# Router constants made once, semaphores cleared in the next stage, and three remainders on VectorE

**Profiler page.** The page is one execution under the profiler, slowest core; times in us unless marked ns, Lnnn a source line. Parts: engine busy times, 40 slices in busy tenths (PEclk is TensorE's granted clock), DMA queues, the critical chain, the costliest instruction groups (busy, mean ns, idle before and its releaser), DMA issues. The chain is left out here.

```text
span 2078.0 us, 49417 instructions
## 1 busy us (share of the span) xinstructions
PE 1859.4 (89%) x14556; PEld 1575.9 (76%) x14557; DVE 1185.6 (57%) x2863; ACT 837.3 (40%) x1757; POOL 761.3 (37%) x1292
## 2 busy tenths in 40 slices
PE   5999996769999999999976899999559979999997
PEld 4888884658888888888864677777447768888886
DVE  4788785965333333333335788887566655444443
ACT  2667665612222222222213666666432234222222
POOL 4877874013333333232321232332233323333333
PEclk9999998579999999999997999999779999999999
DMA  6511110201111111111114612111112223333332
GB/s 211 192 45 38 38 46 27 81 18 29 26 30 25 30 25 28 27 28 28 25 28 155 222 61 63 53 61 54 47 41 74 75 61 50 55 50 56 52 54 38
DMA packets 116454, 122.09 MB, mean 59 GB/s; under 512 B 21568, under 2 KB 105536, under 8 KB 116384
## 3 DMA queue, kind: packets, MB, share of 16 engines
q1 hardware_dynamic: 90224, 85.85, 13.2%
q0 software_dynamic: 26160, 35.34, 10.4%
HBM read 64.12 MB, written 48.63 MB: 54 GB/s over the span
## 5 line engine op out<-in xcount | busy, mean ns | idle before, releaser
L56 DVE TENSOR_TENSOR f0r_hT_low<-bank,f0r_hT_high 128x512 fp32r<-128x512 f32 x134 | 92.7, 692 | 324.6 <-ACT f0r_hT_high L1524 324.6
L1514 ACT ACTIVATE f0r_sg<-bank 128x512 f32<-128x512 f32 x134 | 80.2, 599 | 479.0 <-PE bank L1439 479.0
L732 ACT COPY a_weightsT<-bank 128x512 f32<-128x512 f32 x256 | 148.2, 592 | 108.8 <-PE bank L898 105.8
L1439 PE MATMUL bank<-high,f0r_xT_high 128*128 x536 | 180.7, 418 | 9.2 <-issue 8.6
L1439 PE MATMUL bank<-low,f0r_xT_high 128*128 x536 | 167.7, 394 | 0.0
L1439 PE MATMUL bank<-high,f0r_xT_low 128*128 x536 | 166.9, 392 | 0.0
L727 ACT ACTIVATE a_scores<-a_scores 128x512 f32<-128x512 f32 x256 | 161.0, 641 | 10.0 <-POOL a_scores L393 9.8
L898 PE MATMUL bank<-ident,a_scores 128*128 128x128 f32 x1024 | 155.4, 280 | 0.7 <-ACT a_kT L716 0.4
L393 POOL TENSOR_TENSOR a_scores<-a_scores,a_mx 128x512 f32<-128x512 f32 x128 | 131.9, 1041 | 46.4 <-DVE a_mx L514 46.2
L1514 ACT ACTIVATE f1r_sg<-bank 128x512 f32<-128x512 f32 x71 | 42.4, 598 | 247.7 <-PE bank L1439 247.7
L898 PEld LDWEIGHTS bank<-ident,a_scores 128*128 128x128 f32 x1024 | 116.4, 144 | 24.0 <-issue 20.6
(11 more groups left out here) (276 smaller groups left out, 4762.2 us busy)
## 6 DMA issues: line engine op xcount, KB each, us to landing
f1r_xin<-slots_in SPq DMA_DIRECT2D x71, 128.0 KB, 2.0
slots_in<-a_zeros SPq DMA_DIRECT2D x32, 258.0 KB, 2.7
a_ctxT<-ctx SPq DMA_DIRECT2D x64, 128.0 KB, 2.1
raw<-L_ffn_w SPq DMA_DIRECT2D x2, 4096.0 KB, 15.5
X<-a_xw SPq DMA_DIRECT2D x64, 128.0 KB, 2.0
sums<-a_xw SPq DMA_DIRECT2D x32, 128.0 KB, 1.8
raw_down<-L_ffn_w SPq DMA_DIRECT2D x1, 4096.0 KB, 18.2
rows<-r_rows SPq DMA_DIRECT2D x32, 128.0 KB, 1.7
```

The costliest lines, as they stand in the source:

```text
L56: return dve.tensor_tensor(out, whole, high.bitcast(F32), ALU.subtract)
L732: act.copy(PTs[:, j % 2, :], PT[j % 2][:]).then_inc(pt_copied, 1)
L1439: last = pe.matmul(out, lhs(a, c), w(b, c), start=start and number == 0 and c == 0, stop=stop and number == 2 and c == chunks - 1)
L1514: act.activation(sg[:, r, :], Gb[r][:], ACT.Silu).then_inc(silu_done, 1)
```

**Timings so far.**

| what | value |
|---|---|
| time, median of 3 (lowest, highest) | 2078.3 us (2077.65, 2078.89) |
| the profiled execution | 2079.75 us, its span 2078.0 us |
| TensorE busy | 1859.4 us (89%) |
| VectorE busy | 1185.6 us (57%) |
| ScalarE busy | 837.3 us (40%) |
| GpSimd busy | 761.3 us (37%) |
| mean granted clock | 0.952 |
| attention 0 to router 0 | last VectorE instruction of the one at 347.4 us, first of the other at 357.0 us |
| attention 1 to router 1 | last at 1490.1 us, first at 1497.6 us |

**Computes.**

```python
x = x + xattn0(layernorm(x), ctx)          # 16 heads, masked
x = x + ffn0(layernorm(x))                 # 4 experts, 1024 wide, top 2
x = x + xattn1(layernorm(x), ctx)          # q and k normalised
x = x + ffn1(layernorm(x))                 # 8 experts, 512 wide, top 2, and a shared one

def ffn(xf):                               # per layer
    probs = softmax(xf @ router_w + router_b)
    tk_probs, tk_idx = top_k(probs, 2)
    w = tk_probs / sum(tk_probs)
    out = swiglu(xf, sWg, sWu, sWd)        # layer 1 only
    for e in range(E):
        out += w_of(e) * swiglu(xf, Wg[e], Wu[e], Wd[e])
    return out
```

**Change tried.** The matrices and numbers of both routers are made once, by GpSimd at the start of attention 0, and kept for the whole program. A stage's semaphores are no longer cleared in a block behind it: GpSimd clears them inside the next stage, and those of the last stage in one block at the end. In router 1 VectorE makes the remainders of the three shared matrices in place of GpSimd: the first ahead of its wait for the counts, the others at the end of its chain.

```diff
     def phase_sems(self, ctx, prefix):
-        taken = []
-
-        def clear():
-            with self.nc.Block() as block:
-
-                @block.gpsimd
-                def _(pool):
-                    for s in taken:
-                        pool.sem_clear(s)
+        taken, sems = [], ExitStack()
+
+        def retire():
+            self.retired[1].close()
+            self.retired = taken, sems
...
-        sems = ctx.enter_context(ExitStack())
-        ctx.callback(clear)
+        ctx.callback(retire)
         return sem
+
+    def clear_retired(self, pool):
+        for s in self.retired[0]:
+            pool.sem_clear(s)
+
+    def numbers(self, pool, taken, ready):
...
+        link(pool.memset(self.upper[:], 1.0))
+        pool.affine_select(out=self.upper[:], ...)
+        pool.memset(self.ones[:], 1.0)
+        link(pool.iota(ints[:, 0, 0:8], pattern=[[-1, 8]], base=8, channel_multiplier=0))
+        pool.tensor_copy(self.idx_rev[:], ints[:, 0, 0:8])
...
 # attention, GpSimd, behind its own memsets
+            if first:
+                core.numbers(pool, ints, numbers_made)
+            else:
+                core.clear_retired(pool)
 # router, GpSimd
-            link(pool.memset(upper[:], 1.0))
...
-            pool.tensor_copy(st["spare"][:], past[:]).then_inc(consts, 1)
             if not second:
-                link(pool.iota(row_ints[:], pattern=[[1, P]], base=0, channel_multiplier=0))
-                pool.tensor_copy(row_no[:], row_ints[:]).then_inc(consts, 1)
                 link(pool.tensor_tensor(shift_by[:, 0], st["norm"][:, :, 0], st["norm"][:, :, 2], ALU.mult))
                 pool.tensor_scalar(shift_by[:, 1], shift_by[:, 0], -1.0, 0.0, ALU.mult, ALU.add).then_inc(shift_ready, 1)
-            if second:
-                for which in range(3):
-                    pool.wait_ge(shared_high, which + 1)
-                    rest(pool, core.shared(1, which), core.shared(None, which), core.shared(0, which))
+            core.clear_retired(pool)
 # router, TensorE and VectorE
-            pe.wait_ge(consts, 7 if second else 8)
...
-            dve.wait_ge(consts, 7 if second else 8)
+
+            def shared_low(which):
+                dve.wait_ge(shared_high, which + 1)
+                rest(dve, core.shared(1, which), core.shared(None, which), core.shared(0, which))
...
+            if second:
+                shared_low(0)
             dve.wait_ge(prefix, 1)
...
             if second:
+                shared_low(1)
+                shared_low(2)
                 return
 # experts, GpSimd
             if not routed:
                 scatter(moe, st, pool, xin, x_ready, sent)
+                core.clear_retired(pool)
                 return
...
                 if within(i, 1, n + 1):
                     add(i - 1, 1 - p)
+                if isinstance(i, int) and i == 1:
+                    core.clear_retired(pool)
 # build, behind both layers
+        with nc.Block() as block:
+
+            @block.gpsimd
+            def _(pool):
+                core.clear_retired(pool)
+        core.retired[1].close()
```

More of the change, by code:

```diff
@@ L131, in sem, with link @@
             return taken[-1]
-        sems = ctx.enter_context(ExitStack())
-        ctx.callback(clear)
-        return sem
+        ctx.callback(retire)
+        return sem
+    def clear_retired(self, pool):
+        for s in self.retired[0]:
+            pool.sem_clear(s)
+    def numbers(self, pool, taken, ready):
+        made = [0]
+        def link(ins):
+            made[0] += 1
+            ins.then_inc(ready, 1)
+            pool.wait_ge(ready, made[0])
+        ints, nt = taken, self.nt
+        link(pool.memset(self.upper[:], 1.0))
+        pool.affine_select(out=self.upper[:], in_=self.upper[:], compare_op=ALU.is_gt, fill=0.0, base=0,
+                           pattern=[[1, P]], channel_multiplier=-1)
+        pool.memset(self.ones[:], 1.0)
+        link(pool.iota(ints[:, 0, 0:8], pattern=[[-1, 8]], base=8, channel_multiplier=0))
+        pool.tensor_copy(self.idx_rev[:], ints[:, 0, 0:8])
+        link(pool.iota(ints[:, 1, :], pattern=[[1, P]], base=0, channel_multiplier=0))
+        pool.tensor_copy(self.count_up[:], ints[:, 1, :])
+        link(pool.iota(ints[:, 2, 0:nt], pattern=[[P, nt]], base=0, channel_multiplier=0))
+        pool.tensor_copy(self.tok_no[:], ints[:, 2, 0:nt])
+        link(pool.iota(ints[:, 3, 0:2 * nt].rearrange("p (w t) -> p w t", w=2), pattern=[[0, 2], [P, nt]], base=1,
+                       channel_multiplier=1))
+        pool.tensor_copy(self.meta[:, :, :, 1].rearrange("p t w -> p w t"),
+                         ints[:, 3, 0:2 * nt].rearrange("p (w t) -> p w t", w=2))
+        link(pool.iota(ints[:, 4, 0:1], pattern=[[0, 1]], base=1 + nt * P, channel_multiplier=1))
+        pool.tensor_copy(self.spare[:], ints[:, 4, 0:1])
     def sem(self, name):
@@ L217, in attention @@
             mask = sb("mask", [P, P])
+            ints, numbers_made = sb("ints", [P, 5, P], mybir.dt.int32), sem("numbers_made")
             xn = sb("xn", [P, 2, D])
@@ L1082, in router @@
         sb = lambda name, shape, dt=F32: core.sb(N + name, shape, ctx, dt)
[L1083 to L1086, removed]
+        upper, ones, tok_no, row_no = core.upper, core.ones, core.tok_no, core.count_up
+        idx_rev, tile_no = core.idx_rev[:, 8 - E:], core.count_up[:, 0:S]
         LG = st["logits"]
@@ L1096, in router @@
         if not second:
-            row_ints, row_no = sb("row_ints", [P, P], mybir.dt.int32), sb("row_no", [P, P])
             of_slot_i, of_slot = sb("of_slot_i", [P, 2, 2, nt], mybir.dt.int32), sb("of_slot", [P, 2, 2, nt])
@@ L1103, in router @@
             rows_ready, rows_kept = sem("rows_ready"), [sem(f"rows_kept{r}") for r in range(4)]
-        consts, to_exp, expd, counted, prefix, chain = (sem(s) for s in ("consts", "to_exp", "expd", "counted", "prefix", "chain"))
+        to_exp, expd, counted, prefix, chain = (sem(s) for s in ("to_exp", "expd", "counted", "prefix", "chain"))
         pool_chain, shared_loaded, shared_high = sem("pool_chain"), sem("shared_loaded"), sem("shared_high")
@@ L1210, in _ @@
             along = lambda a: a[:].unsqueeze(2).broadcast_to(shape)
-            idx = idx_rev[:].unsqueeze(1).broadcast_to(shape)
-            dve.wait_ge(consts, 7 if second else 8)
+            idx = idx_rev.unsqueeze(1).broadcast_to(shape)
+            def shared_low(which):
+                dve.wait_ge(shared_high, which + 1)
+                rest(dve, core.shared(1, which), core.shared(None, which), core.shared(0, which))
             link(tt(LG[:], LG[:], st["norm"][:, :, (2, 1)[moe.layer]].unsqueeze(2).broadcast_to(shape), ALU.mult))
@@ L1262, in _ @@
             end = a
-            link(tt(cmp_tile[:], tile_no[:].unsqueeze(2).broadcast_to([P, S, E - 1]),
+            link(tt(cmp_tile[:], tile_no.unsqueeze(2).broadcast_to([P, S, E - 1]),
                     end[:, 0:E - 1].unsqueeze(1).broadcast_to([P, S, E - 1]), ALU.is_ge))
@@ L1732, in layer @@
             "logits": sb("logits", [P, moe.nt, moe.E]), "rb": sb("rb", [P, moe.E]),
-            "meta": sb("meta", [P, moe.nt, 2, 2]),
-            "spare": sb("spare", [P, 1]), "slot": sb("slot", [P, 2, moe.nt], mybir.dt.int32),
+            "meta": core.meta, "spare": core.spare, "slot": sb("slot", [P, 2, moe.nt], mybir.dt.int32),
             "packed": sb("packed", [P, moe.turns], mybir.dt.int32),
@@ L1755, in build @@
         core.eps = core.sb("eps", [P, 1])
+        core.upper, core.ones, core.count_up = (core.sb(s, [P, P]) for s in ("upper", "ones", "count_up"))
+        core.idx_rev, core.tok_no = core.sb("idx_rev", [P, 8]), core.sb("tok_no", [P, nt])
+        core.meta, core.spare = core.sb("meta", [P, nt, 2, 2]), core.sb("spare", [P, 1])
+        core.retired = [], ExitStack()
         moes = [Moe(layer, nt, io) for layer in range(2)]
```

**Estimate beforehand.** TensorE is busy 89% of the span, but the change acts where it idles, between stages and in the routers. Savings of 7.5 + 6.7 + 4.7 + 3.3 = 22.2 us off 2078.3 give 2056 us, range 2050 to 2062.

**Outcome.** New time over old: 0.995, so faster.

The changed kernel takes 2066.89 us (median of 5 runs, 2065.5 to 2070.5), the kernel before on the same chip 2078.44 us (5 runs, 2077.65 to 2079.84). The ratio is 0.995, 95% interval 0.9939 to 0.9961: 11.6 us faster, half of the 22 us that were forecast, and outside the forecast range. The profiled execution took 2065.5 us, its span is 2063.7 us, 14.3 us less than the span of before. It is the fastest of the five, and the profiled one of before, with 2079.75 us, is near the longest, so about 2.7 us of these 14.3 are differences between executions.

A forecast was written before the change was run, and what follows sets the result against it.

The forecast's parts named there:

- the time between the stages: Stage changes and both routers, where TensorE idles: end of stage, clears, constants and VectorE's chain follow one another; savings 22.2 us.
- the two ways from an attention into a router: Stage changes with clears, then constants, leaving VectorE idle 9.38 and 7.36 us; 7.5 and 6.7 us were to be saved.
- the other four stage changes: Remaining stage changes with clears, except the last clear: about 1.2 us saved each, 4.7 us together.
- 3.3 us net for the remainders: Second router: VectorE loses about 5.7 us beside GpSimd; making three remainders itself takes 3.5 us, one during a wait.
- The sum of the terms: Whole kernel: 7.5 + 6.7 + 4.7 + 3.3 = 22.2 us saved.
- the cost of GpSimd beside VectorE: Second router: during GpSimd's remainders VectorE's 0.43 us multiplication takes 2.46 us; two multiplications and one comparison lose about 5.7 us.
- the constants and the clears cost nothing that shows: Constants at the first attention's head fit GpSimd's wait for the first loads; they and clears inside stages cost nothing.
- every microsecond saved between the stages moves all that comes later: Between stages and in both routers, work runs in sequence, so each saving shortens the whole kernel equally, 22.2 us in all.
- a danger in the loops of the attentions: GpSimd's new offset against VectorE costs 0.4 us in each of 64 tiles, 25.6 us, giving 2082 us; slower: chance 0.02.

**Why the prediction was wrong, and what of it held.**

The forecast was 22.2 us off 2078.3, that is 2056 us, between 2050 and 2062. The changed kernel took 2066.9 us. The time between the stages shrank about as forecast; but the change also moved the matrices and tiles of the experts in SBUF, and the matmuls of the two routed expert stages, slower at the new addresses, gave 10.8 us of the gain back.

**What held: the time between the stages.** The forecast took 7.5 and 6.7 us off the two ways from an attention into a router. Measured in the two traces: 8.5 and 7.0 us. It took 4.7 us for the other four stage changes and 3.3 us net for the remainders. The four stretches that hold these (router 0 up to its experts, routed experts 0 to the end of attention 1, shared to routed experts 1, router 1 up to the shared expert) gained 1.1, 1.2, 1.4 and 4.3 us, 8.0 us together as forecast. The second of these holds the whole of attention 1, whose stretch took 409.4 to 411.3 us in three kernels without the change and 408.2 to 410.6 in four with it, so its 1.2 us are not shown by themselves. The sum of the terms was right within 2 us: with the matmuls' slowdown taken away by 32 empty bytes in SBUF, and nothing else changed, the kernel took 2058.6 us against 2079.2 us of the kernel before, 20.6 us less.

**What held: the cost of GpSimd beside VectorE.** While GpSimd made the remainders, VectorE's multiplication of two tiles took 2.46 us and its reduction of one, in the same stretch, 0.42 us as ever; now the multiplication takes 0.43 us. The reduction, in the kernel before, beside GpSimd's remainders:

```profile
1506.01 0.42 DVE L1230 TENSOR_REDUCE r_small<-r_big 128x32 f32<-128x256 f32 x1
```

The Trainium skill, page "SBUF — State Buffer", section "SBUF: two separate sides", has VectorE and GpSimd share a pair of ports that is locked for a whole instruction, for VectorE with two SBUF inputs against a GpSimd instruction that reads SBUF; this trace agrees, by 2.46 us against 0.43.

**What held: the constants and the clears cost nothing that shows.** At the head of the first attention GpSimd made the constants from 2.99 to 5.82 us and started the first tile's statistics at 5.78 us instead of 4.57, and TensorE's first matmul, which waits for a load, came at 11.86 us (12.37 before). Three kernels without the change reach the last logits of attention 0 between 345.6 and 347.4 us, so the 1.45 us that the changed kernel is ahead there are not put down to the change.

**The step that failed: that every microsecond saved between the stages moves all that comes later and that the loops themselves stay.** The forecast saw a danger in the loops of the attentions, by the offset of GpSimd against VectorE, and priced that at 0.4 us a tile. These loops kept their time (neither of the two stretches that hold them is longer than before). It was the loops of the routed experts that changed, by 0.11 us a tile in layer 0 and 0.05 us in layer 1, 7.4 and 3.4 us together, and by something that the forecast left out, at no cost and without a reason: the kept constants, 2.2 KB of a partition, were allocated ahead of the expert matrices, and that changed the distance in SBUF between the matrix that a matmul streams and the tile that it holds (the tile's offset in a partition less the matrix's). The main cause of the half-lost gain is this distance modulo 128 bytes. With 64 a matmul of the down projection with the low part took 113.4 ns from start to start, with 32, as the change left it, 118.0 ns; the three passes of the projection lose 2.7 to 5.1 ns a matmul in layer 0. Counted from each matmul's start to the next one's over the whole stage, the down projections took 5.2 us of the 7.4 in layer 0 and 2.7 of the 3.4 in layer 1; the gate and up projections took most of the rest, 2.0 and 0.7 us. The proof has two sides. The kernel before, with no instruction changed and 64 bytes left empty so that the distance became 0, took 2092.9 us, 13.7 us more. The changed kernel, with 32 bytes left empty so that the distance became 64 again while no operand stood at its old offset (modulo 128), took 2058.6 us, 8.3 us less than without them. And it is TensorE by itself: where no other engine and no DMA was at work, successive matmuls of the down projection's third pass took 113.4 ns with distance 64 and 119.9 with 32.

**What stays open.** The runs show that the distance sets the time of the down projections, not which two reads of SBUF meet, and not that every product follows it. The gate and up projections (512 columns a matmul) don't follow the same order: with the low part they took, in layer 0 from start to start, 230.4 ns at a distance of 64 (two kernels), 232.8 at 96, 233.5 at 32 (two kernels), but 230.9 and 232.2 at 0. With the high part and the low part of xT the distance is 0 in all seven kernels, and the time went from 227.3 to 232.2 ns all the same, so something else, perhaps what the neighbours in the sequence read, has a part in it. Distances that are not multiples of 32 were not tried. That the period is 128 bytes is not shown either: 64 and 0 differ, so it is not 64, but modulo 256 the four distances are 64, 224, 32 and 128, and a period of 256 would fit as well.

**What to carry to other kernels.**

A tensor that is added or moved shifts every SBUF address behind it, and a loop at the limit of TensorE can lose over 1% by that alone, with the same instructions: here 64 empty bytes took the routed experts of layer 0 from 648.2 to 657.4 us. When a change that should touch only the gaps also makes TensorE's busy time grow with the same count of matmuls, compare single matmuls from start to start in both traces, and try pads of 32, 64 and 96 bytes between the matrix that is streamed and the tile that is held before the change itself is judged; which one is best was measured here for one kind of product alone. Waits between stages can be read off the profile and added up: here the sum of 22 us held within 2 us once the addresses were set right.

**What the runs showed of the hardware.**

In the down projections of this kernel the time of an fp32r matmul with 256 moving columns, from its start to the next one's, depends on where its two SBUF operands stand to each other: with the low part and layer 0, 113.4 and 113.5 ns at a distance of 64 modulo 128 bytes, 116.4 at 96, 118.0 at 32, and 120.0 and 120.4 at 0. The gate and up projections, with 512 columns, don't show this order. The Trainium skill, page "SBUF — State Buffer", section "SBUF: two separate sides", states that on the engines' side only the port pair of VectorE and GpSimd causes contention and that TensorE never waits on anyone, and gives TensorE a second, independent read port for the loading of weights. Here TensorE's matmuls took up to 6% longer by addresses alone, at a granted clock of 1.00, and also where no other engine and no DMA was at work (113.4 against 119.9 ns). So where its own two operands stand does matter to TensorE's speed, and on that the measurement decides; whether one of its reads waits for the other, no run here shows.
